# Eight-core attention and quantised feed-forward kernel: causal diagonal added by VectorE in PSUM, Heron square-root norms, new step orders, last head group split in two banks, dummy transposes at four places

**Trace summary.** One profiled execution on the slowest core, in us unless ns is written; L12 is line 12 of the kernel. 1 busy time (PEld: TensorE's weight loads), 2 busy tenths in 40 slices (PEclk: granted clock), 3 DMA queues, 4 the chain that ended last, 5 costly groups with the idle time before them and its releaser, 6 DMA issues.

```text
span 318.4 us, 6386 instructions; the slowest of 8 cores (311.3 to 318.4 us)
## 1 busy us (share of the span) xinstructions
PE 293.3 (92%) x1811; PEld 267.3 (84%) x1811; DVE 227.3 (71%) x501; ACT 171.3 (54%) x325; POOL 86.1 (27%) x86
## 2 busy tenths in 40 slices
PE   7767999899999999999999999999999998998832
PEld 7757988799988899988898899998888997888731
DVE  3588789848998456799447856499686859995263
ACT  3276956645976452479336723397566327663200
POOL 1529979723000007072400066000000080400000
PEclk9797999999999999999999999999999999999675
DMA  5872122313000001122200013000000011000000
GB/s 145 220 156 68 30 75 65 78 57 102 0 0 2 1 3 33 35 66 67 81 21 2 0 36 115 20 1 1 2 0 20 16 37 33 0 3 1 16 2 16
DMA packets 10643, 12.95 MB, mean 41 GB/s; under 512 B 880, under 2 KB 8048, under 8 KB 10608
## 3 DMA queue, kind: packets, MB, share of 16 engines
q1 hardware_dynamic: 10336, 12.27, 14.3%
q10 hardware_dynamic: 272, 0.26, 0.3%
HBM read 12.26 MB, written 0.26 MB: 39 GB/s over the span
## 4 chain that ended last, share of the span: by engine, by line
PE 86%; DVE 6%; issue 4%; ACT 2%; DMA 1%; DVEq 0%; ACTq 0%
PE product L505 32%; PE score L505 31%; PE shared L505 15%; PE max_rows L604 1%; PE shared L593 1%; PE shared L634 1%; DMA y<-x_own 1%; PE score L585 1%; PE score L695 1%; PE product L529 1%; DVE logits L905 1%; ACT c_hi L820 1%; DVE logits L885 1%; DVE y L1023 1%; DVE ht_lo L871 0%
## 5 line engine op out<-in xcount | busy, mean ns | idle before, releaser
L795 ACT ACTIVATE logits<-score 128x512 f32<-128x512 f32 (+1 forms) x72 | 40.8, 573 | 55.1 <-DVE largest L979 43.3
L505 PE MATMUL score<-u_hi,ht_hi 128*128 128x512 f32 (+3 forms) x192 | 66.5, 347 | 1.4 <-ACT logits L795 1.4
L505 PE MATMUL product<-p_hi,h_hi 128*128 128x512 f32 (+3 forms) x192 | 66.0, 344 | 0.4 <-DVE c_lo L871 0.4
L505 PE MATMUL score<-u_lo,ht_hi 128*128 128x512 f32 (+3 forms) x192 | 65.2, 340 | 0.0
L505 PE MATMUL product<-p_lo,h_hi 128*128 128x512 f32 (+3 forms) x192 | 65.2, 339 | 0.0
L505 PE MATMUL score<-u_hi,ht_lo 128*128 128x512 f32 (+3 forms) x192 | 65.1, 340 | 0.0
L505 PE MATMUL product<-p_hi,h_lo 128*128 128x512 f32 (+3 forms) x192 | 65.1, 340 | 0.0
L979 DVE TENSOR_TENSOR largest<-score,largest 128x512 f32<-128x512 f32 (+7 forms) x88 | 45.7, 520 | 20.5 <-PE score L585 9.8
L998 DVE TENSOR_TENSOR p_lo<-logits,p_hi 128x512 fp32r<-128x512 f32 (+1 forms) x72 | 50.0, 711 | 8.1 <-ACT p_hi L806 7.8
L799 ACT ACTIVATE logits<-logits 128x512 f32<-128x512 f32 (+1 forms) x72 | 41.8, 601 | 24.6 <-DVE logits L993 24.5
L993 DVE TENSOR_TENSOR logits<-logits,max_rows 128x512 f32<-128x512 f32 (+3 forms) x96 | 45.9, 522 | 8.0 <-PE max_rows L604 8.0
(11 more groups left out here) (141 smaller groups left out, 487.8 us busy)
## 6 DMA issues: line engine op xcount, KB each, us to landing
logits<-x SPq DMA_DIRECT2D x4, 512.0 KB, 5.7
raw<-w_v SPq DMA_DIRECT2D x8, 256.0 KB, 3.8
raw<-w_o SPq DMA_DIRECT2D x8, 256.0 KB, 2.7
raw<-w_q SPq DMA_DIRECT2D x6, 256.0 KB, 3.6
raw<-w_k_t SPq DMA_DIRECT2D x6, 256.0 KB, 2.8
base<-w_v_last SPq DMA_DIRECT2D x4, 256.0 KB, 3.4
logits<-w_q SPq DMA_DIRECT2D x2, 256.0 KB, 5.0
logits<-w_k_t SPq DMA_DIRECT2D x2, 256.0 KB, 5.2
```

The costliest lines, as they stand in the source:

```text
L505: mm = pe.matmul(dst, lhs[a], rhs[b], start=start and i == 0, stop=stop and i == 2)
L795: act.activation(logit_cols(v, f), score_bank(v, f)[:, 0:fill_width(v, f)], ACT.Copy).then_inc(copied, 1)
```

**Timings so far.**

| | us |
|---|---|
| median of 3 runs | 318.87 (318.38 to 319.72) |
| profiled execution | 320.05 |
| span in it, slowest core (core 7) | 318.4 |
| spans of the other cores | 311.3 to 316.5 |
| median span, cores 0 to 3 / 4 to 7 | 314.5 / 315.3 |

**Reference program.**

```python
x = query                                    # (1, 2048, 256) float32; 16 heads of 128
h = layernorm(x)
q, k, v = (h @ w + b for w, b in ...)        # (2048, 16, 128) each
logits = einsum('bthd,bThd->bhtT', q, k) * rsqrt(128)
logits = logits - 1e10 * (1 - (i >= j))      # causal mask
attn = einsum('bhtT,bThd->bthd', softmax(logits), v)
x = x + attn.reshape(1, 2048, 2048) @ w_o + b_o
y = layernorm(x)                             # quantised and dequantised to fp8 e4m3,
x = x + quant_dequant(y) @ quant_dequant(w_ffn).T   # in blocks of 128 elements
```

**Patch.**

- The mask of a diagonal fill is no longer a matmul. VectorE adds a 128x16 mask to the scores in PSUM, ahead of the maximum of the fill's first segment, and waits for that addition. The mask's two constants are laid out the other way round (keys in partitions, the core's rows along the line).
- The reciprocal deviation comes from one step of Heron's rule on the square root and a second reciprocal (the factor 2 that this leaves goes into the scale of the core's own rows); the last two groups of rows share one set of these steps.
- GpSimd scales the query bias, and its first weight split waits until the core's own rows are normed.
- In the last quad the second half's heads are made in two steps of two heads, in a bank each, and the projection of a pair waits for its own pair alone. The feed-forward product writes its two column blocks to two banks and signals each.
- The copy of the last unit's sums waits until both parts of its product are split.
- Dummy transposes stand at four places of TensorE's order instead of two (16, 10, 8 and 8 instead of 16 and 16); the last two places lie in the closing stage.
- All orders of steps are new.

```diff
+NORMS = 4
...
-WARM_MORE = 16
+
+WARM_MORE = [16, 10, 8, 8]
...
+ATTENDED = [(n, p) for n in range(QUADS - 1) for p in range(2)] + [(QUADS - 1, p) for p in range(3)]
...
-PE_ORDER = ("oiqquixxuuuxxqSSSxxSqSSxxtSSmSSuuSSSSSSSSVVuuVtSmVVSSSSrVtSSVVVVVVmVSSSSSSVVVVVSSraaSSSppVtVmpVVVpqq"
-            "VuVrVuVVVVVuuVVSSSSSStSSSSmVVVSrSSSaaSppSppSqqSVuuVtuVumVVSrSSSSVVVtVVVVVVVmVSSSSSVVSSrSSSSaaSSVtVmp"
-            "VVVpppVarVVVpVpVVVVVwVVVzrfappzf")
-ACT_ORDER = ("dGGoGGqdquhdxdxuuhuxxdjqhChCCxCxqCxxCCCEEHCHCEHECHCEHCCCCuCCuuuCEEHHcEsHcCEEHCCCHEEHEECCHHEHEEHEHHEH"
-             "EECECECCCCHHHHcHscCCaaCCCEEHHEHsccEqHqEHuEEHHEEHHuEEHHEEHHuuCCCCCCCCCCEEHHEsHccCEEHCHCCaaCCCqqCuuuuE"
-             "HEsHEcCHcECHEHCCCEHEEHHEEHHEHEHEHEEHHEECHECCCCHsHccFCCCCCCaaCCEEHHEHsccEHEHEaHEEHHEEHEHHEEHkHDwsccza"
+PE_ORDER = ("oiqqiuuxuxuxxSqqSSxxSSxStSumuSSxSSSSVSSSSSVVuuVtVSmSrSSVSSStVVVVVSSSVSVmVVVVVSSraaVSppSppSqqSuuSVuuV"
+            "tVmVSSSrVSSVSVtSSVVVVSmSVVVVVVSSSraaSSppVpSpqSquSVtuVuumVVSrSSSSVStVVVSVVSSSmSVVVVVVVSSSSSSSaaVtVpmp"
+            "VwVVrpprVaVVVpVVVpVVVVVVzifaairppzf")
+ACT_ORDER = ("dGGoGGqqduuhdxuxhuxxdjqhChxCCqxCxCCCEEHHCxCEEHCHCCCEHCCCuCuCuusccCEHCEHCCECHEEHHCEHCEHEEHHEEHHCCCEEH"
+             "CHEHEEHEEHHsccHCCaaCCCqqCuuCuusccEEHHECHEHCCCCEEHHEEHHCCEHCEHEEHHECECHEEHEEHHHsccHCCCaaCCqCqCuCuuuEH"
+             "sccEECHHECHCCCEEHCHEHEEHHECHEHECECCEECHEEHEHHHHsHccFCCCCCCaCaEHwEEHcsHcEHEaHEEHHEEHHEHEHEEHkHDcczsaa"
              "Dz")
-DVE_ORDER = ("nlonqlnnqulyuuxxnuxxlMlMMMMqMMxMxqxMtMxMBBMBMLLBMLMBLMLMMMMMMMMuuuutMBBBBBLBcMMBMcMMMMrBBLtLMLMLLBLB"
-             "BLLBLLBLBLBMBMBMMMMLLLLcLMcMMraaMMMMMpptBBpBLLBLpccBqLqLuBBBBBLLBBLLBruLLLLuuMMMMMMMMMtMMMMBBBBBLLMc"
-             "cMrLMLLMaaMMppMMppMMqMquutuBuBBLBMLBcMMcLMMLMMMLBrBBBLBtLLBLLBLBLLBBBBBMLLMLMMMLLMccMrMeMeeeMMeeMMee"
-             "aeMMMatBBpBLLBLpccppBLBBLBaLrBBBLLpLpLZBZBZLZLZZZLZRZwRRRRccrfappZZZRZRZRZRZRZZf")
-POOL_ORDER = ("WWWWhWWbhWWhWWhWWWWWWWWWWWWWWWWWWWWWW")
+DVE_ORDER = ("nlonqqlynuulxunxunxxlMqMMMMxMMMqxxtMMBBBMBMLxMLMLMMLBMLMMMMMMMuuuutccMBMrMBLMMMLMBMBBBLMLLMtBLBBLBBL"
+             "LMMLLMBBMLBLBBLBBLLLccLMrMaaMppMMppMMqqMMMuuuutBBBBccMLLMrMLMMLMMMBBBBBLLMMLLMtBLBBLBLLMBMBBLBBLLLLc"
+             "McLMMraaMMMpppMpMqMMqMutuuBuBBLBMrccMMLLMMMMMLBBMtBLBLBLBMLLBLBMLBMMBBMBBBLLLLLLLMccMMeMMeeMMeMMMeea"
+             "eaetepBpBBLBwLrcpcprLLBBBBaLBBLLpLLBLBBpLLZZZLZRZRZRZRZRZccfaarppZZZZRZRZRZRZRZf")
+POOL_ORDER = ("WWWWhWWbhWhWWhWWWWWWWWWWWWWWWWWWWWWWW")
...
-        keys_masked = sb("keys_masked", [P, P], F32R)
+
+        mask = sb("mask", [P, STEP])
...
-        def end_bank(r):
-            return score[:, r, :]
+        def end_bank(b):
+            return score[:, b, 0:DM]
...
             if n < QUADS - 1:
                 return part_[:, 2 * p:2 * p + 2, :]
-            return part_[:, :, p * P:(p + 1) * P]
+            if p == 0:
+                return part_[:, :, 0:P]
+            return part_[:, 2 * p - 2:2 * p, P:OWN]
 
         def pieces(n, p):
 
 
             if n < QUADS - 1:
                 return [(2 * p + i, slice(0, OWN), i * OWN) for i in range(2)]
-            return [(e, slice(p * P, (p + 1) * P), e * P) for e in range(QUAD)]
+            if p == 0:
+                return [(e, slice(0, P), e * P) for e in range(QUAD)]
+            return [(2 * p - 2 + i, slice(P, OWN), i * P) for i in range(2)]
...
+        def norm_tiles(first, last):
+
+            tiles = slice(0, HALVES) if first == 0 else slice(HALVES + GROUP * (first - 1), HALVES + GROUP * last)
+            return [t[:, tiles, :] if len(t.shape) == 3 else t[:, tiles] for t in first_norms]
+
         def norm_scratch(k):
-
-            tiles = slice(0, HALVES) if k == 0 else slice(HALVES + GROUP * (k - 1), HALVES + GROUP * k)
-            return [t[:, tiles, :] if len(t.shape) == 3 else t[:, tiles] for t in first_norms]
+            return norm_tiles(k, k)
+
+        def norm_steps(k):
+            return norm_tiles(k, k if k < NORMS - 1 else GROUPS)
...
-            sp.dma_start(base[:, 0:P], key_no.broadcast_to([P, P])).then_inc(constants_loaded, 16)
+            sp.dma_start(base[:, 0:STEP], row_no.broadcast_to([P, STEP])).then_inc(constants_loaded, 16)
...
+            pool.wait_ge(column_loaded, 16)
+            pool.tensor_scalar(bq_col[:, :], column[:, 0:HEADS], SCALE, None, ALU.mult).then_inc(bias_scaled, 1)
...
+                    if k == 0:
+
+                        pool.wait_ge(h_done, 1)
...
-                                   (u_hi[:, c, v % 2, :, first:], u_lo[:, c, v % 2, :, first:]), k == 0 and c == 0, not is_diagonal(v, f) and c == DC - 1)
-                if is_diagonal(v, f):
-                    if v == 0:
-                        pe.wait_ge(mask_done, 1)
-                    dst, cols = masked_cols(v, f)
-                    eye = ident_step[:, :].unsqueeze(1).broadcast_to([P, cols, STEP])
-                    mm = pe.matmul(dst, keys_masked[:, :], eye, start=False, stop=True)
+                                   (u_hi[:, c, v % 2, :, first:], u_lo[:, c, v % 2, :, first:]), k == 0 and c == 0, c == DC - 1 and k == len(FILLS[v % 2][f]) - 1)
                 mm.then_inc(scored, 1)
...
-                units = HALVES * n + (p + 1 if n == QUADS - 1 else HALVES)
+                units = UNITS - 1 if (n, p) == (QUADS - 1, 0) else HALVES * (n + 1)
...
-                split_read("a", n, r if n == QUADS - 1 else 1)
+                split_read("a", n, 1 if n < QUADS - 1 else max(k - 1, 0))
...
+                need(pe, result_done, r)
                 for b in range(DC):
                     rows = yq_t[:, b, r * P:(r + 1) * P]
-                    pe.matmul(end_bank(r)[:, b * DM:(b + 1) * DM], rows, wf_t_hi[:, b, :], start=True, stop=False)
-                    mm = pe.matmul(end_bank(r)[:, b * DM:(b + 1) * DM], rows, wf_t_lo[:, b, :], start=False, stop=True)
-                mm.then_inc(ffn_done, 1)
-
-            def warm(_):
-
-                for _ in range(WARM_MORE):
-                    pe.transpose(score[:, 0, 0:P], ident[:, :], ident[:, :])
+                    pe.matmul(end_bank(b), rows, wf_t_hi[:, b, :], start=True, stop=False)
+                    pe.matmul(end_bank(b), rows, wf_t_lo[:, b, :], start=False, stop=True).then_inc(ffn_done, 1)
+
+            def warm(k):
+
+
+                bank = score[:, 0, :] if k < 2 else max_rows
+                for _ in range(WARM_MORE[k]):
+                    pe.transpose(bank[:, 0:P], ident[:, :], ident[:, :])
...
-                act.wait_ge(var_done, k + 1)
+                act.wait_ge(var_done, k + 1 if k < NORMS - 1 else GROUPS + 1)
...
+                if v == UNITS - 1:
+
+                    act.wait_ge(c_lo_done, DC * UNITS)
...
-                _, moments, std, rstd, shift = norm_scratch(k)
+                _, moments, std, rstd, shift = norm_steps(k)
                 n = std.shape[1]
                 if k == 0:
                     link(dve.reciprocal(rstd, std))
-                    link(dve.tensor_tensor(shift, rstd, rstd, ALU.mult))
-                    link(dve.scalar_tensor_tensor(shift, moments[:, :, 1], LN_EPS, shift, ALU.add, ALU.mult))
-                    link(dve.tensor_scalar(shift, shift, -0.5, 1.5, ALU.mult, ALU.add))
-                    link(dve.tensor_tensor(rstd, rstd, shift, ALU.mult))
+                    link(dve.scalar_tensor_tensor(shift, moments[:, :, 1], LN_EPS, rstd, ALU.add, ALU.mult))
+                    link(dve.tensor_tensor(shift, shift, std, ALU.add))
+                    link(dve.reciprocal(rstd, shift))
+
                     for i in range(HALVES):
                         ins = dve.tensor_scalar(own_rows[:, i, :], y[:, i, :], moments[:, i, 0:1], rstd[:, i:i + 1], ALU.subtract, ALU.mult)
                     ins.then_inc(h_done, 1)
                     return
 
-                first, newton, last = (max_rows[:, i * GROUP:i * GROUP + n] for i in range(3))
-                dve.reciprocal(first, std).then_inc(dve_step, 1)
-                linked[0] += 1
-                link(dve.reciprocal(rstd, std))
-                link(dve.tensor_tensor(newton, first, rstd, ALU.mult))
-                link(dve.scalar_tensor_tensor(newton, moments[:, :, 1], LN_EPS, newton, ALU.add, ALU.mult))
-                link(dve.tensor_scalar(newton, newton, -0.5, 1.5, ALU.mult, ALU.add))
-                dve.tensor_tensor(last, newton, rstd, ALU.mult).then_inc(dve_step, 1)
-                linked[0] += 1
-                link(dve.tensor_tensor(rstd, newton, rstd, ALU.mult))
-                dve.scalar_tensor_tensor(shift, moments[:, :, 0], -1.0, last, ALU.mult, ALU.mult).then_inc(norm_done, 1)
+                first, twice, half = (max_rows[:, i * 2 * GROUP:i * 2 * GROUP + n] for i in range(3))
+                link(dve.reciprocal(first, std))
+                link(dve.scalar_tensor_tensor(twice, moments[:, :, 1], LN_EPS, first, ALU.add, ALU.mult))
+                link(dve.tensor_tensor(twice, twice, std, ALU.add))
+                link(dve.reciprocal(half, twice))
```

(82 more changed lines are left out.)

**Estimate beforehand.** The prediction took TensorE's matmuls to bound the kernel from about 60 to 293 us and chains of small steps its ends. Its terms, 4.8 + 1.8 + 2 - 1 = 7.6 us of gain, gave 311.2 us, range 307 to 315.5 us.

**Effect.** New time over old: 0.9715, so faster.

| | before | after |
|---|---|---|
| median, us | 319.3 (318.38 to 319.80) | 310.12 (309.90 to 310.24) |
| ratio to the kernel before, 95% interval | | 0.9715 (0.9688 to 0.9741) |
| profiled span of the slowest core, us | 318.4 | 308.4 |
| spans of the eight cores, us | 311.3 to 318.4 | 306.8 to 308.4 |

The changed kernel is faster by 2.85%, at 310.12 us. One further run of it, left out here, was slow: 329.33 us, with cores 0 and 1 at 327.5 and 327.8 us and a granted clock of 0.89, the other six at 306.4 to 311.5 us.

The account below looks back on a forecast made before the run.

Parts of the forecast that it names:

- the term for the masks: Diagonal fills: each mask matmul takes about 0.12 us of TensorE, forty are 4.8 us, nearly all on the path.
- the term for the closing stage: Closing stage: later sums' copy, half-hidden projection wait, two-bank feed-forward and a better clock gain 2 us together.
- TensorE is at 9 tenths of every slice from 60 to 293 us: Main span: TensorE at 9 tenths or more with almost no waits, so each matmul removed shortens it.
- VectorE's forty additions: Mask additions in PSUM: some 0.3 us apiece, 12 us of VectorE's time, charged as 1 us of loss.
- the danger from 44 to 60 us: VectorE busy for 15.48 of 16 us there, without idle time for the additions; 1 us charged for that.
- The opening gains 1.8 us: Opening: the wait separating GpSimd's split from the own rows' norms, batched norms and new order gain 1.5 to 2 us.
- the projection's 1.85 us wait: Closing stage: the projection's wait for split heads is half hidden behind the second pair, part of the 2 us.
- something: Closing stage: a clock better than 0.50 of 300 to 305 us adds an unsized part of the 2 us.
- The strongest way to a slower kernel: Additions stall TensorE at every diagonal fill: all 12 us exposed, 322 us; chance of slower 0.04.

**Why the prediction was right: the sum held, its terms less so.**

The kernel was forecast at 311.2 us (307 to 315.5 us) and took 310.12 us. The sum, 7.6 us of gain, was 1.6 us short, and it came as near as that in part by luck: the term for the masks was too large (4.8 us, of which 2.6 us showed), and the term for the closing stage was too small for the slowest core (2 us, where that core gained 4.3 us).

The main cause of the 9 us is three things together. The forty mask matmuls have left an engine that is busy for 223 to 224 of 225 us from 60 us on, in an order that hides the additions which replace them: with the mask given back to TensorE the changed kernel took 312.7 us, so that is 2.6 us. TensorE's clock no longer falls during the last heads: without the dummies of the closing stage the kernel took 312.65 us, so that is 2.5 us. The remaining 4 us are read from the traces and were not undone one by one: they lie in the opening (the first score matmul 2.0 us earlier in the mean, the moved query matmuls taken off), in the closing chain at full clock (1.4 us) and in a smaller spread of the cores.

- **A mask matmul costs TensorE 0.12 us, forty of them 4.8 us.** Too much. That figure came from one fill with 128 columns. Over the trace of the kernel before, from the start of a mask matmul to the start of the next matmul it is 0.114 us for the 24 of 128 columns and 0.038 us for the 16 of 64 columns: 3.3 us. A group of instructions with two shapes has to be priced by shape. With the mask given back to TensorE, 2.6 us of it showed in the time. That TensorE is at 9 tenths of every slice from 60 to 293 us was nearly so: the slices at 263 us and 287 us show 8, and in all it is idle for 1.3 us from 60 to 285 us.
- **VectorE's forty additions cost 12 us of its time and 1 us of the kernel's.** Its own time was sized too low: an addition takes 0.27 us in the mean (10.7 us in all) and the maximum behind it starts 0.17 us later, 17 us in all. The 1 us held only because the orders were new: in the changed kernel TensorE is idle for 1.7 us from 60 to 285 us, and for 1.0 us with the mask given back to it, so the additions cost it 0.6 us. In the kernel before with nothing but the mask moved, TensorE's idle time from 60 to 285 us rose from 1.3 to 4.5 us, and the time was 320.19 us beside 319.1 us: no gain at all (in the mean of the cores a loss, 316.3 us beside 314.8 us). The prediction looked for the danger from 44 to 60 us alone, where VectorE was busy for 15.48 of 16 us; most of the loss came later, in stretches where its busy share was under 80%.
- **The opening gains 1.8 us by the new wait, the norms and the order.** The size was right (2.0 us), one of its causes was not. In the kernel before, GpSimd's split of the first weight and VectorE's norm of the own rows meet on four of the eight cores. On core 7 this shows as a long instruction (2.70 us for two normalisations of 0.73 us together), from which the term was made; on the other three VectorE simply starts later. Core 2, timeline of the kernel before:

```profile
6.51 2.50 POOL L461 TENSOR_TENSOR wq_lo<-logits,wq_hi 128x512 fp32r<-128x512 f32 x2 [4.60 <-ACT wq_hi L731]
6.76 1.05 DVE L902 TENSOR_SCALAR logits<-logits 128x2 f32<-128x2 f32 x1
7.92 1.11 DVE L903 TENSOR_TENSOR logits<-logits 128x2 f32<-128x2 f32 x1
9.13 0.73 DVE L905 TENSOR_SCALAR logits<-y,logits 128x256 f32<-128x256 f32 x2
```

  Steps of 0.16 us on two columns take over 1 us while the two splits run (6.51 to 9.01 us), and the norm starts at 9.13 us, when they are over. The changed kernel norms at 6.5 to 7.0 us on every core. With the new wait removed it still did, and took 310.08 us: it is the bias, now scaled by GpSimd behind a load of its own, that holds the split back. The price is a new wait of TensorE for the weight's low part (0.5 to 1.7 us), smaller than what it replaces (2.0 to 2.8 us for the own rows on those four cores). With Newton's step in place of Heron's the kernel took 310.53 us, within its scatter.

  The prediction left two things of the opening out, and both show in the traces. The first query matmul starts only 1.0 us earlier in the mean (11.1 us instead of 12.1 us). The twelve query matmuls that moved behind the first score matmul took 1.5 to 2.7 us ahead of it (2.2 us in the mean), since on five of the eight cores the granted clock is 0.50 over some or all of them; behind it they take 1.4 us on seven cores and 1.8 us on one. (The low clock is not gone by that: in the changed kernel it is 0.50 until 28.8 to 30.8 us on seven cores, now over the first scores.) And the second set of dummy transposes is ten instead of sixteen, 1.1 us instead of 1.9 us. How much of the 2.0 us each of these and the order of the opening bring was not tried apart.

  The Trainium skill, "SBUF — State Buffer", section "Who interferes with whom", says that GpSimd and VectorE in a two-port mode share a port pair which the one that starts first keeps for its whole instruction; the trace agrees, with two small VectorE steps that end at 7.81 and 9.03 us, each 0.02 us after one of the two GpSimd splits, and a norm that starts behind them.
- **The closing stage gains 2 us.** Right for a core at full clock, too small for the slowest. Before, six cores took 22.3 to 23.0 us from the first quantised transpose to the end and two took 25.2 and 25.3 us; one of these two was the slowest and set the time. After, all take 20.9 to 21.1 us. At full clock the gain is mostly 1.4 us: the product's copy starts 0.31 us after that transpose instead of 1.09 us, since the sums' copy no longer stands ahead (0.8 us); with the second half's heads in one bank again the stage took 0.6 us more; from the last quantisation step to the end it is 0.3 us shorter, with the feed-forward product in two banks; and a new gap on VectorE (below) takes 0.35 us back.

  One step behind this term did not happen. The prediction had the projection's 1.85 us wait half hidden behind the second pair, and that overlap does not take place: on all eight cores the first projection starts 0.15 us after the low part of the second pair, 1.5 us after its own, because the bank it writes is the one that the second pair leaves; the wait is 1.27 us instead of 1.85 us only since the last split is shorter.

  The other 2.9 us of the slow cores come with the lower clock. The prediction counted it as "something"; it should have asked on how many of eight cores it falls, because the metric takes the worst one. With no dummies there it fell on two cores of the profiled execution again, and in each of the four runs two or three of the eight cores ended 2 to 5 us above the others; with them it fell that early on none of 40 cores in five profiled executions.

  The Trainium skill, "TensorE: Matmul & The Clock Gate", section "What's actually happening", says that the array's clock goes by how busy the array has been and has two levels; the traces agree, with heads' matmuls 0.11 us apart at the granted clock of 1.00 and 0.21 us apart at 0.50, and on each core where it fell in those matmuls an idle stretch of TensorE of 1.06 or 1.44 us ahead of the fall. Six of the eight cores had the same idle stretches before the change and no fall in the heads' matmuls, so on which core it comes is not set by the program's order alone.
- **The strongest way to a slower kernel: the additions stall TensorE at every diagonal fill.** It did not come to pass, and a mild form of it is real: in the old orders they cost as much as the masks.

The spread of the cores is a result of its own. Before, the spans of one execution reach from 311.3 to 318.4 us: the first score matmul starts between 28.5 and 32.7 us (a collision on four cores, a granted clock of 0.50 for a while on seven), and two cores lose the clock near the end. After, the spans reach from 306.8 to 308.4 us. The mean core gained 7.2 us and the slowest 10.0 us.

**What to carry to other kernels.**

Moving a small operation from the bounding engine to one with idle time may pay only if the order of the work is made anew around it: here the same move brought nothing in the old order and 2.6 us in the new one, which was made for it. On several cores the slowest one sets the time, so look at every core's trace before pricing a term: an event that hits one or two of eight (a lost clock, two engines that meet on a port) costs its full length. A few dummy matmuls in a pause can be worth more than the pause itself, if real matmuls follow it: sixteen dummies were worth 2.5 us here, around a pause of 1.44 us. And a step given a bank of its own gains an overlap only if the next user of a bank does not have to wait for it: follow the banks in turn before counting on it.

**What was not expected of the hardware.**

In the changed kernel VectorE is idle for 0.46 us between two dependent steps of the last rows' norm, on all eight cores. Core 4, timeline:

```profile
297.88 0.43 DVE L1092 BATCH_NORM_STATS2 logits<-y 128x6 f32<-128x256 f32 x1
298.76 0.18 DVE L1094 BATCH_NORM_AGGREGATE logits<-logits 128x2 f32<-128x6 f32 x1 [0.46 <-DVE logits L1092]
```

For the first half's rows, 16 us earlier in the same trace, the second step starts 0.52 us after the first, here 0.88 us. With the second half's heads in one bank, which is one VectorE instruction fewer, the gap stands one instruction later. Core 3 of that run, timeline:

```profile
297.53 0.43 DVE L1092 BATCH_NORM_STATS2 logits<-y 128x6 f32<-128x256 f32 x1
298.06 0.18 DVE L1094 BATCH_NORM_AGGREGATE logits<-logits 128x2 f32<-128x6 f32 x1
298.70 0.35 DVE L1096 TENSOR_SCALAR logits<-y,logits 128x256 f32<-128x256 f32 x1 [0.46 <-DVE logits L1094]
```

The aggregation follows at 0.53 us, and the step behind it starts 0.64 us later instead of 0.29 us. With the mask given back to TensorE (39 VectorE instructions fewer) neither gap is there, and the closing stage takes 20.56 us in the mean, 0.37 us less. With Newton's step in place of Heron's (7 VectorE instructions more) the gap stands four instructions earlier, between two updates of the result.

Counted along VectorE's own records in the trace, sequencer records included, it is the same place each time: 1211 records stand ahead of the late one in the changed kernel, with one bank, with Newton's step, without GpSimd's wait and without the closing dummies, on all eight cores of each. The kernel before and the one with the mask given back have only 1180 and 1165 records in all, and no such gap. In the same five kernels the record with 827 ahead of it, a maximum behind an addition of the mask, starts 0.52 to 0.54 us after the addition instead of 0.17 us. The kernel before with only the mask moved has 1263 records and neither gap; its program differs from the first steps on. So within the changed kernel and its variants the 0.35 us hang on how far into VectorE's program an instruction stands, and not on what it does; what causes them was not tried.
